# The product with w1 in three products of rounded parts, K and V rings of three slots, and new orders

## The diff under test

`hidden` takes three products of rounded parts instead of one f32 product. For it `copy_norm` writes a rounded copy and a full one, a new GpSimd stage `norm_rest` makes the remainder, `gain_of_w1` writes the rounded w1, and a new VectorE stage `rest_w1` its remainder. The raw w1 is loaded into the room of the buffer of the gelu. K and V are kept in rings of three tiles in place of four. All places and banks are other ones; the lists of the units are cut here, except for the stages spoken of.

```diff
+SLOTS = 3
+RING = SEQS * SLOTS
 PE_AT (UNIT qk, values, ... : other places)
     PAIR:
-         norm_T="60 71 99 131 150 176 195 216 267 292 326 335 374 411 418 424",
-         hidden="62 81 101 137 155 179 197 217 275 295 329 339 377 416 421 425",
+         norm_T="60 78 100 132 149 176 195 214 270 293 322 335 371 411 418 422",
+         hidden="63 80 104 138 153 181 198 217 277 296 330 339 376 416 420 424",
     UNIT:
-    qk="1 2 12 15 26 29 45 ...
+    qk="1 2 10 11 24 27 44 ...
-    turn_q="3 11 21 27 41 ...
+    turn_q="4 12 19 21 40 ...
     ONCE:
-    ONCE: dict(bias_of_w1="13"),
+    ONCE: dict(bias_of_w1="3"),
 ACT_AT
-         half_bias="116",
+         half_bias="7",
-         gain_of_w1="47")}
+         gain_of_w1="20")}
 POOL_AT
+         norm_rest="50 61 79 102 113 130 135 140 178 197 216 224 253 271 273 275"),
 DVE_AT
-         norm_of_w1="27",
+         norm_of_w1="19",
+         rest_w1="47"),
 BANK: all other banks

-        w1 = sb("w1", [P, LAYERS, 2 * HID])
+        w1_hi = sb("w1_hi", [P, LAYERS, 2 * HID], F32R)
+        w1_lo = sb("w1_lo", [P, LAYERS, 2 * HID], F32R)
-        KT = sb("KT", [P, 4, SEQS, TPS, P])
-        Vb = sb("Vb", [P, SEQS, TPS, HEADS, DH + 1])
-        Va = sb("Va", [P, SEQS, TPS, HEADS, DH + 1])
+        KT = sb("KT", [P, 4, SEQS, SLOTS, P])
+        Vb = sb("Vb", [P, SEQS, SLOTS, HEADS, DH + 1])
+        Va = sb("Va", [P, SEQS, SLOTS, HEADS, DH + 1])
-        mT = sb("mT", [P, 2, WIDE])
+        mT = sb("mT", [P, WIDE])
+        mT_hi = sb("mT_hi", [P, 2, WIDE], F32R)
+        mT_lo = sb("mT_lo", [P, 2, WIDE], F32R)
+        w1 = gl.rearrange("p a c n -> p (a c n)")[:, 0:LAYERS * 2 * HID].rearrange("p (l n) -> p l n", l=LAYERS)

             def hidden(p):
                 pe_once.wait_ge(ac_mT, p.m + 1)
                 pe_once.wait_ge(set_w1, 1)
+                pe_once.wait_ge(set_w1_lo, 1)
...
                     for n in (1, 0):
-                        m = pe.matmul(banks[bank][0:rows, WIDE * n:WIDE * (n + 1)],
-                                      w1[:, p.layer, HID * n + first:HID * n + first + rows], mT[:, p.par, :],
-                                      start=True, stop=True)
+                        o = banks[bank][0:rows, WIDE * n:WIDE * (n + 1)]
+                        cols = slice(HID * n + first, HID * n + first + rows)
+                        pe.matmul(o, w1_hi[:, p.layer, cols], mT_hi[:, p.par, :], start=True, stop=False)
+                        pe.matmul(o, w1_lo[:, p.layer, cols], mT_hi[:, p.par, :], start=False, stop=False)
+                        pe_once.wait_ge(po_m, p.m + 1)
+                        m = pe.matmul(o, w1_hi[:, p.layer, cols], mT_lo[:, p.par, :], start=False, stop=True)

             def copy_norm(p):
                 act_once.wait_ge(pe_nT, p.m + 1)
                 act_once.wait_ge(pe_h, due(NCH * (p.m - 1)))
-                copy(mT[:, p.par, :], banks[bank_of("norm_T", p.m)][:, 0:WIDE]).then_inc(ac_mT, 1)
+                turned = banks[bank_of("norm_T", p.m)][:, 0:WIDE]
+                copy(mT_hi[:, p.par, :], turned).then_inc(ac_mT, 1)
+                act_once.wait_ge(po_m, p.m)
+                copy(mT[:], turned).then_inc(ac_mF, 1)

             def values(u):
                 act_once.wait_ge(pe_v, u.n + 1)
-                act_once.wait_ge(pe_O, due(2 * (u.n - PASS + 1)))
-                if u.n >= PASS:
-                    act_once.wait_ge(moved[u.seq][u.tile], moves_done(u.tile, u.n // PASS))
+                act_once.wait_ge(pe_O, due(2 * (u.n - RING + 1)))
+                if u.n >= RING:
+                    m = u.m - SLOTS
+                    act_once.wait_ge(moved[u.seq][m % TPS], moves_done(m % TPS, m // TPS + 1))

             def gain_of_w1(p):
                 act_once.wait_ge(set_b1, 1)
                 for l in range(LAYERS):
-                    m = act.activation(w1[:, l], w1[:, l], ACT.Copy, scale=small[:, S_LNG + l:S_LNG + l + 1])
+                    m = act.activation(w1_hi[:, l], w1[:, l], ACT.Copy, scale=small[:, S_LNG + l:S_LNG + l + 1])

+            def norm_rest(p):
+                pool_once.wait_ge(ac_mF, p.m + 1)
+                pool_once.wait_ge(pe_h, due(NCH * (p.m - 1)))
+                pool.tensor_tensor(mT_lo[:, p.par, :], mT[:], mT_hi[:, p.par, :], ALU.subtract).then_inc(po_m, 1)

+            def rest_w1(p):
+                dve_once.wait_ge(set_w1, 1)
+                for l in range(LAYERS):
+                    m = dve.scalar_tensor_tensor(out=w1_lo[:, l], in0=w1[:, l], scalar=small[:, S_LNG + l:S_LNG + l + 1],
+                                                 in1=w1_hi[:, l], op0=ALU.mult, op1=ALU.subtract)
+                m.then_inc(set_w1_lo, 1)
```

More of the change, by code:

```diff
@@ L35 @@
 PE_AT = {
[L36 to L55, removed]
@@ L56 @@
-    PAIR: dict(out_proj="47 61 87 117 139 162 185 209 253 278 310 328 363 394 410 417",
-         mid="52 64 93 121 141 166 189 211 257 285 317 331 368 398 415 420",
-         norm_T="60 71 99 131 150 176 195 216 267 292 326 335 374 411 418 424",
-         hidden="62 81 101 137 155 179 197 217 275 295 329 339 377 416 421 425",
[L60 to L63, removed]
@@ L64 @@
-    NORMS: dict(y0_T="0 5 9 17 206 221 242 262"),
-    ONCE: dict(bias_of_w1="13"),
-    LAST: dict(turn_x="163 186 207 220 412 422 426 428")}
-ACT_AT = {
[L68 to L97, removed]
@@ new lines @@
+    UNIT: dict(qk="1 2 10 11 24 27 44 57 79 82 99 111 128 133 148 167 212 219 224 236 251 264 273 280 289 318 321 "
+            "336 340 348 361 373",
+         values="5 6 13 14 25 30 38 39 81 87 98 102 135 136 150 172 213 223 226 227 253 255 282 284 308 326 327 "
+            "343 353 366 367 374",
+         turn_q="4 12 19 21 40 58 59 67 92 103 120 122 143 159 162 187 222 225 237 248 260 275 281 292 301 325 "
+            "334 347 354 372 379 380",
+         turn_k="8 15 28 29 50 61 66 88 93 101 118 131 144 161 165 188 229 231 235 258 267 287 288 297 323 331 "
+            "341 355 359 375 389 390",
+         scores="9 20 34 37 54 64 73 94 95 108 127 134 147 164 173 192 232 234 247 263 274 294 295 304 328 333 "
+            "346 358 370 378 392 393",
+         probs_0="17 32 41 48 69 71 90 105 114 116 140 151 168 170 190 199 238 240 254 268 285 299 307 311 337 344 "
+            "363 365 383 394 399 401",
+         probs_1="18 33 42 49 70 72 91 106 115 119 141 152 169 174 191 200 239 241 259 269 286 300 310 312 338 345 "
+            "364 377 384 395 400 402",
+         times_v0="22 35 45 52 74 76 96 109 123 125 145 154 177 179 193 203 242 244 261 271 290 302 314 316 349 351 "
+            "368 385 387 397 406 408",
+         times_v1="23 36 46 53 75 77 97 110 124 126 146 155 178 180 196 204 243 245 262 272 291 303 315 317 350 352 "
+            "369 386 388 398 407 409",
+         turn_o="31 43 55 56 83 84 112 113 129 130 157 158 182 183 206 207 249 250 266 276 305 306 319 320 356 "
+            "357 382 391 403 405 413 414"),
@@ new lines @@
+    PAIR: dict(out_proj="47 62 86 117 137 163 185 209 252 278 309 324 360 396 410 417",
+         mid="51 65 89 121 139 166 189 211 257 283 313 329 362 404 415 419",
+         norm_T="60 78 100 132 149 176 195 214 270 293 322 335 371 411 418 422",
+         hidden="63 80 104 138 153 181 198 217 277 296 330 339 376 416 420 424",
+         down="68 85 107 142 156 184 202 218 279 298 332 342 381 421 423 426"),
+    BETWEEN: dict(x_T="171 194 210 228",
+         gates="175 197 215 233",
+         back="201 216 230 256"),
@@ new lines @@
+    NORMS: dict(y0_T="0 7 16 26 208 221 246 265"),
+    ONCE: dict(bias_of_w1="3"),
+    LAST: dict(turn_x="160 186 205 220 412 425 427 428")}
+ACT_AT = {
+    UNIT: dict(squares="8 9 21 24 36 39 55 64 80 82 97 107 119 124 136 151 193 201 211 224 240 250 259 265 274 293 297 "
+            "309 314 323 331 341",
+         values="13 14 23 25 37 46 49 53 87 88 96 100 125 126 141 155 195 212 213 215 241 243 267 269 286 302 303 "
+            "320 328 336 338 353",
+         norms="10 19 34 35 48 59 60 78 85 94 105 117 127 135 142 158 205 206 220 239 247 263 264 276 289 298 "
+            "307 321 322 334 339 345",
+         copy_q="12 22 31 33 50 66 67 71 92 102 115 116 131 145 148 168 208 216 225 236 246 262 266 278 283 301 "
+            "316 324 329 342 346 349",
+         copy_k="16 27 40 41 58 68 70 89 93 99 113 123 132 147 149 169 218 219 223 244 254 272 273 282 299 305 "
+            "315 325 330 343 352 354",
+         exps_0="29 43 51 56 72 74 90 103 110 112 129 138 152 154 170 179 226 230 242 255 270 280 287 290 311 317 "
+            "332 335 350 356 358 360",
+         exps_1="32 44 52 57 73 75 91 104 111 114 130 139 153 159 171 180 229 231 245 256 271 281 288 291 312 318 "
+            "333 347 351 357 359 361",
+         copy_out="42 54 61 62 83 84 108 109 120 121 143 144 163 164 183 184 237 238 258 260 284 285 295 296 326 "
+            "327 348 355 362 363 366 367"),
+    PAIR: dict(hi="4 17 30 45 76 86 106 133 188 204 235 253 268 292 310 319",
```

(174 more changed lines are left out.)

## The computation

```python
def _layer(x, wqkv, qs, ksc, wo, lg, lb, w1, b1, w2, b2):
    h = shift_token(x)
    q, k, v = jnp.split(h @ wqkv, 3, axis=-1)            # 8 heads of 64
    q = l2norm(q) * qs
    k = l2norm(k) * ksc
    q, k = rotary_xpos(q, k)
    o = local_attention(q, k, v)                         # windows of 64: own and previous
    x = x + o @ wo
    h = shift_token(x)
    h = (h - h.mean(-1, keepdims=True)) / jnp.sqrt(h.var(-1, keepdims=True) + 1e-05) * lg + lb
    h = h @ w1 + b1                                      # 128 -> 2 x 341
    a, g = jnp.split(h, 2, axis=-1)
    h = a * jax.nn.gelu(g, approximate=False)
    return x + h @ w2 + b2

x = x + 0.5 * ffn(layernorm(x))                          # ffn: two layers
x = x + gated_recurrence(layernorm(x))
x = x + 0.5 * ffn(layernorm(x))
```

## Where the time went without the edit

| what | value |
|---|---|
| time, median of three | 361.2 us (361.01 to 362.26) |
| profiled execution's span, slowest of its cores | 359.9 us |
| TensorE matmuls busy | 333.2 us (93%) |
| VectorE / ScalarE / GpSimd busy | 309.6 / 270.1 / 247.4 us (86 / 75 / 69%) |
| share of TensorE in the chain that ended last | 68% |
| `hidden` (L624): records, mean of one | 192, 382 ns |
| ScalarE's copy of 128x256 out of PSUM (mT) | 385 ns |
| GpSimd's subtraction of 128x512 (S) | 1041 ns |

### Profiler output for the unedited kernel

One profiled execution on the slowest core, in us unless ns is written; L12 is line 12 of the kernel. 1 busy time (PEld: TensorE's weight loads), 2 busy tenths in 40 slices (PEclk: granted clock), 3 DMA queues, 4 the chain that ended last, 5 costly groups with the idle time before them and its releaser, 6 DMA issues.

```text
span 359.9 us, 9940 instructions; the slowest of 8 cores (357.9 to 359.9 us)
## 1 busy us (share of the span) xinstructions
PE 333.2 (93%) x3544; PEld 273.4 (76%) x3544; DVE 309.6 (86%) x1063; ACT 270.1 (75%) x587; POOL 247.4 (69%) x387
## 2 busy tenths in 40 slices
PE   0589999999999999999788889999999999999995
PEld 0468788888888888877565568788888788889973
DVE  3999999978997986988899999998969999886563
ACT  3488687868885887689879996968859896785551
POOL 4497899997858867645034887886878699993310
PEclk9998999999999999999999999999999999999999
DMA  6953200001011101100010400200101111100001
GB/s 158 315 170 75 47 17 18 0 4 43 19 31 31 30 9 27 31 2 1 2 30 1 92 2 14 48 17 17 32 3 30 31 32 32 31 15 19 2 15 44
DMA packets 8865, 13.84 MB, mean 38 GB/s; under 512 B 1264, under 2 KB 3952, under 8 KB 8816
## 3 DMA queue, kind: packets, MB, share of 16 engines
q1 hardware_dynamic: 8816, 13.21, 14.3%
HBM read 5.23 MB, written 0.52 MB: 16 GB/s over the span
## 4 chain that ended last, share of the span: by engine, by line
PE 68%; DVE 14%; POOL 6%; issue 4%; ACT 4%; DMA 2%; SPq 0%; DVEq 0%; ACTq 0%; POOLq 0%
PE banks L539 18%; PE banks L624 10%; PE banks L588 8%; PE banks L604 6%; PE banks L565 6%; PE banks L515 5%; PE banks L640 5%; PE banks L517 4%; PE banks L516 4%; DVE S L1020 2%; DVE rsin L1002 2%; POOL S L945 2%; POOL rot L919 2%; DVE ss L1009 2%; DVE rot L1002 2%
## 5 line engine op out<-in xcount | busy, mean ns | idle before, releaser
L919 POOL TENSOR_TENSOR rot<-rot,rsin 128x512 f32<-128x512 f32 x64 | 82.1, 1287 | 13.3 <-DVE rsin L1002 13.1
L1020 DVE CUSTOM_DVE_ANT_0 S<-banks,cst,rn 128x128 f32<-128x128 f32 x256 | 72.3, 346 | 5.6 <-PE banks L566 4.6
L945 POOL TENSOR_TENSOR S<-S,mn 128x512 f32<-128x512 f32 x64 | 66.3, 1041 | 15.0 <-DVE mn L1020 14.5
L515 PE MATMUL banks<-wqkv_hi,hT 128*128 128x512 f32 x96 | 45.0, 469 | 5.4 <-POOL hT_lo L912 3.3
L720 ACT ACTIVATE sq<-banks 128x512 f32<-128x512 f32 x64 | 36.8, 599 | 16.9 <-PE banks L517 14.0
L756 ACT ACTIVATE PT<-banks 128x512 f32<-128x512 f32 x64 | 36.9, 598 | 11.7 <-PE banks L539 11.5
L624 PE MATMUL banks<-mT,w 128*128 128x256 f32 (+1 forms) x192 | 44.7, 382 | 0.9 <-ACT mT L699 0.9
L1002 DVE TENSOR_TENSOR rot<-banks,rope 128x512 f32<-128x512 f32 x64 | 43.5, 680 | 2.4 <-ACT sq L720 1.5
L1002 DVE TENSOR_TENSOR rsin<-banks,rope 128x512 f32<-128x512 f32 x64 | 43.5, 680 | 0.0
L705 ACT ACT_TABLE_LOAD x30 | 38.5, 1283 | 3.5 <-POOL Va L907 3.0
L539 PE MATMUL banks<-cst,rot 128*128 128x128 f32 x256 | 38.1, 275 | 3.0 <-DVE rsin L1002 1.1
(11 more groups left out here) (134 smaller groups left out, 800.2 us busy)
## 6 DMA issues: line engine op xcount, KB each, us to landing
Va<-Vb SPq DMA_DIRECT2D x56, 130.0 KB, 2.3
w_in<-in_wqkv SPq DMA_DIRECT2D x3, 256.0 KB, 6.0
w_in<-in_wqkv SPq DMA_DIRECT2D x1, 768.0 KB, 10.0
w<-in_w SPq DMA_DIRECT2D x2, 341.0 KB, 7.7
xs<-in_x SPq DMA_DIRECT2D x4, 128.0 KB, 6.8
wo<-in_wo SPq DMA_DIRECT2D x1, 512.0 KB, 6.7
rope<-in_consts SPq DMA_DIRECT2D x1, 512.0 KB, 9.7
out<-xs SPq DMA_DIRECT2D x4, 128.0 KB, 1.9
```

The source lines that it names most:

```text
L515: pe.matmul(o, hi, wqkv_hi[:, u.layer, cols], start=True, stop=False)
L919: pool.tensor_tensor(c4[:, heads], c4[:, heads], s4[:, heads, 1::-1, :], ALU.add).then_inc(po_add, 1)
L945: pool.tensor_tensor(s4, s4, least, ALU.subtract).then_inc(po_S, 1)
L1020: m = dve.tensor_tensor_reduce(S[:, u.par, half, h % 4, :], banks[bank_of("scores", u.n, e)][:, P * j:P * (j + 1)], mask, rn[:, u.n % 4, h ...
```

## Measured

Change in run time: +2.1%.

| | time |
|---|---|
| before | 361.5 us (361.0 to 362.3) |
| after | 369.1 us (368.8 to 369.3) |
| ratio after / before | 1.0209, 95% interval 1.0189 to 1.0229: slower by about 2% |
| span, slowest core of the profiled execution | 367.2 us (359.9 before) |
| TensorE busy | 331.3 us, 90% (333.2 us, 93% before) |

The account below looks back on a forecast made before the run. TensorE was taken to be busy nearly everywhere from the third slice on. 361.2 - 6.5 (`hidden`) + 2.5 (start) = 357.2, with a little for the new orders 356.5 us; range 351.0 to 361.0.

Parts of the forecast that it names:

- What bounds the kernel: From the third slice on TensorE is busy nearly everywhere, except around the middle and the end, so shortening a stage there pays.
- The price of the early bias: At the start, TensorE stands about 6 us where it now does some 2.6 us of work; charged 2.5 us.
- The gain of `hidden`: On TensorE, eighteen products at 0.115 us save 0.55 us a pair; 12 of 16 pairs counted, 6.5 us.
- the tail: In the tail, GpSimd's second copy and subtraction, about 1 us before the third product, eat the gain of `hidden`.
- The way to the other side: In `hidden`, third product waits some 0.8 us every pair, 12.8 us, ending at 367.7 us; slower overall given 0.13.
- The new orders as neutral to slightly good: The changed stage orders of the engines cost nothing or help a little, taking the sum from 357.2 to 356.5 us.

## Review

### Why the prediction was wrong

The forecast was 356.5 us, 351 to 361; measured were 369.1 us. **The main cause is the start.** In the new orders TensorE's bias of w1 stands behind the first two `qk` stages, and GpSimd's scaling of the rotary tables ahead of the first rotation. Both wait for loads that land near 21 to 22 us. The engines take their stages in a fixed order, so everything behind them waits too, and the first `hidden` starts 10.4 us later than before. Moved into the kernel before, the early bias alone makes it 9.5 us slower (361.3 to 371.0 us); moved back in the kernel after, both stages together win 5.0 us (369.1 to 364.1 us), and either one alone nothing (372.7 us with the bias moved back, in one execution, and 370.5 us with the tables). The start is not all: with both moved back the kernel is 2.8 us slower than before although `hidden` wins 3.1 us, so some 5.9 us come from the rest of the change, which no run took apart.

- **What bounds the kernel.** I took it that TensorE sets the pace nearly everywhere after the start. The runs fit that, more strictly than I used it, as a lag at its start was not taken up later: the early bias alone left the kernel before about 9.7 us behind at 42 us, and as much to the end.
- **The price of the early bias: the step that failed.** The bias moved to behind the first two `qk` stages, where it waits for the late weights. I took a wait of 6 us, set against some 2.6 us of work that the kernel before does in it (3.1 us by its records), and charged 2.5 us. The wait was right: 6.5 us, to 21.99 us. But to charge only the work takes it that the idle time of that stretch is swallowed by the new wait, and most of it came again: in the kernel before with the bias early, TensorE's other waits between 13 and 60 us still add up to 2.5 us on one core, and to 3.4 us without the early bias. And the work behind the wait was not priced. In the kernel after the granted clock was 0.53 in 22 to 32 us (0.83 before), the 24 bias products took 4.7 us, and 2.55 us when useless work filled the wait, and the products of v ran at half pace. The first transposes of q began at 26.6 us in place of 15.9 us and the first scores at 32.1 us in place of 22.3 us, so the other engines had little to do either: VectorE was busy for 4.2 of those 10 us, and for 8.7 before. The term was 9.5 us by the run that has it alone, not 2.5; in the kernel after, where the rotary tables hold the start as well, both together were 5.0 us.
- **The early rotary tables.** The prediction looked at the new place of one stage that runs once, the bias, and not at the others. `rope_rest`, the scaling of the rotary tables, at place 3 of GpSimd would have held the start as well: with the bias late and this one early TensorE waited 8.4 us for the first rotation, and the kernel took 372.7 us (one execution).
- **The gain of `hidden`: right in direction, mis-sized.** I took 0.55 us a pair from a pace of 0.115 us a product, and 6.5 us for twelve pairs (6.6 by these figures). The pace was 0.12 us, and the best pairs took 2.2 us, where most took 2.6 before. But all 16 together won 3.1 us (43.0 to 39.9 us). In some the third product waits for the remainder, up to 0.6 us beyond the pace and 1.9 us in all on one core; I had expected that in the tail alone. The rest goes into slower first products and the step to the next stage.
- **The way to the other side** that I named, the third product waiting 0.8 us in every pair, came near the measured time (367.7 us) by luck: those waits were 1.9 us in all in place of 12.8, and only reduced a gain.
- **The new orders as neutral to slightly good** did not hold. With both early stages late the kernel is still 2.8 us slower (1.0083, 1.0050 to 1.0115), though `hidden` wins 3.1. By the traces, at equal work that kernel is about 4 us behind at the first `hidden`, level around 179 to 192 us, 3 us behind after the recurrence, at 206 us, and 2.0 us at the end. Its first scores begin at 22.5 us, against 22.3 us before, so its lag is made between them and the first `hidden`, and once more in the recurrence. There the granted clock was 0.73 in 192 to 200 us on one core, and 1.00 in the kernel before. That is read from the traces alone; no run undid those places, and neither the rings of three slots nor the added copies and subtractions were tried by themselves. What makes this rest stays open.

After a wait of 6.5 us for a load the 24 products of the bias took 4.7 us, and 2.55 us where useless work filled the wait. The Trainium skill, "TensorE: Matmul & The Clock Gate", section "HAM oscillation — how this bites in real kernels", has a wait for a DMA lower the array's clock, so that the work behind it starts slow; the trace agrees. The rounded products over 256 columns start about 118 ns apart here. From the formula for an isolated matmul at full clock in the section "Back-to-back issue gap" of the same page of the Trainium skill I work out an estimate of 109 ns; the measurement decides.

### What to carry to other kernels

Where engines run fixed orders, price each stage that waits for a load by all that stands behind it on its engine, and look at every stage that moved ahead of the first real work, on every engine: here two early ones hid each other, and taking away one showed nothing (372.7 and 370.5 us, against 364.1 us without both). The lag of some 9.7 us that the early bias made at the start of the kernel before was paid in full at the end (9.5 us); compare the first milestone of both traces before anything in the middle. That wait on TensorE, 5.5 us, cost more than its length, as the work behind it ran at half the clock for some 10 us.

### What was not expected of the hardware

- Behind a wait of 6.5 us TensorE ran at a granted clock of 0.53 in 22 to 32 us, though it was busy for 9.5 of those 10 us; 24 products of one column took 4.72 us there, and 2.45 us (with both early stages moved back) and 2.55 us (with useless work in the wait) where TensorE had been at work ahead of them.
- On one core useless transposes in the wait kept the bias near full pace (2.55 us), but the products 3.6 us later, at 26.0 us, ran at half pace again, though TensorE had idled for less than a microsecond from the transposes on (0.49 and 0.32 us). Another core of the same run kept the full clock there.
- Rounded products over 256 columns, each with a weight load of its own, start 118 ns apart, half the distance of those over 512 columns (0.23 us): the weight loads add nothing that shows.
